# Edge loop of a graph-attention layer: steering numbers of a group kept in registers, and a closing loop that waits by five tiles

## What was changed

A second table, `plan`, holds in consecutive words what a group needs: its lowest tile, the number of tiles it covers, and the flag. VectorE loads the three words in one instruction when it first meets the group (in `seek`), TensorE two of them (in `turn_maxima`), into registers of which there are six sets, chosen by the group's place in the ring of six; the later helpers of the same group take them from there, three to four rounds long. The loads of the paths for a flag or a number above one (`beyond`) are as they were. In the closing loop the wait for all 25 scaled own rows becomes a wait in each round for the rows of that round.

```diff
@@
+            plan = sb(st, "plan", [1, NG * 4], I32)
@@ tensor
+                spans = [pe.alloc_register(f"pe_spans{k}") for k in range(SLOTS6)]
+                redo = pe.alloc_register("pe_redo")
...
-                def turn_maxima(x):
-                    many = named(pe, limits, x, 2)
+                def turn_maxima(x, s6):
+                    pe.load([spans[s6], redo], plan[0:1, bass.ds(x * 4 + 1, 2)])
+                    many = pe.snap(redo, min_val=1, max_val=2)
...
-                def give_am(g, s, s2):
-
-                    many = named(pe, ranges, g, NT)
+                def give_am(g, s, s2, s6):
+
+                    many = pe.snap(spans[s6], min_val=1, max_val=NT)
...
                 def sum_group(g, s, s6):
-                    many = named(pe, ranges, g, NT)
+                    many = pe.snap(spans[s6], min_val=1, max_val=NT)
...
@@ vector
-                done(dve.tensor_scalar(lim[:, :, 2], down[:], 1.0, None, ALU.add))
+                pl, ra = (t[:].rearrange("p (g f) -> p g f", f=4) for t in (plan, ranges))
+                done(dve.tensor_copy(pl[:, :, 0], ra[:, :, 0]), wait=False)
+                done(dve.tensor_copy(pl[:, :, 1], ra[:, :, 2]), wait=False)
+                done(dve.tensor_scalar(pl[:, :, 2], down[:], 1.0, None, ALU.add))
...
+                lows, spans, redos = ([dve.alloc_register(f"dve_{n}{k}") for k in range(SLOTS6)]
+                                      for n in ("low", "spans", "redo"))
+
+                def low_of(s6):
+                    return dve.snap(lows[s6], min_val=0, max_val=NT - 1)
+
+                def spans_of(s6):
+                    return dve.snap(spans[s6], min_val=1, max_val=NT)
+
+                def redo_of(s6):
+                    return dve.snap(redos[s6], min_val=1, max_val=2)
...
-                def seek(x, s, s2):
-
-                    many = named(dve, limits, x, 2)
+                def seek(x, s, s2, s6):
+
+                    dve.load([lows[s6], spans[s6], redos[s6]], plan[0:1, bass.ds(x * 4, 3)])
+                    many = redo_of(s6)
...
                 def merge(m, c, i):
 
-                    many = named(dve, limits, m, 2)
-                    lo = lowest(dve, ranges, m, NT)
+                    many = redo_of(c)
+                    lo = low_of(c)
...
-                def window_am(g, s, s3):
-
-                    many = named(dve, ranges, g, NT)
-                    lo = lowest(dve, ranges, g, NT)
+                def window_am(g, s, s6):
+
+                    many = spans_of(s6)
+                    lo = low_of(s6)
...
                 def weigh(g, s, s6):
-                    many = named(dve, ranges, g, NT)
+                    many = spans_of(s6)
...
-                def add(g, s):
-                    lo = lowest(dve, ranges, g, NT)
+                def add(g, s, s6):
+                    lo = low_of(s6)
...
-                dve.wait_ge(s_own, NT)
 
                 with dve.Fori(0, NT // NORM) as i:
+                    dve.wait_ge(s_own, i * NORM + NORM)
                     for k in range(NORM):
```

More of the change, by code:

```diff
@@ L1536, in step @@
                     if there(g):
-                        give_am(g, s, at(m, c, i, -1, 2)[1])
+                        give_am(g, s, at(m, c, i, -1, 2)[1], at(m, c, i, -1, SLOTS6)[1])
                     if there(m + 1):
-                        turn_maxima(m + 1)
+                        turn_maxima(m + 1, at(m, c, i, 1, SLOTS6)[1])
                     if there(m + 2):
@@ L1660, in seek @@
                     with dve.If(many > 1):
-                        lo = lowest(dve, ranges, x, NT)
+                        lo = low_of(s6)
                         w = dve.snap(redone)
@@ L1686, in merge @@
                 def merge(m, c, i):
-                    many = named(dve, limits, m, 2)
-                    lo = lowest(dve, ranges, m, NT)
+                    many = redo_of(c)
+                    lo = low_of(c)
                     with dve.If(many > 1):
                         flying = [(m + d, (c + d) % SLOTS3) for d in (-3, -2) if there(m + d)]
-                        los = [lowest(dve, ranges, g, NT) for g, _ in flying]
+                        los = [low_of((c + d) % SLOTS6) for d in (-3, -2) if there(m + d)]
                         w = dve.snap(shrunk)
@@ L1743, in window_am @@
                             w = dve.snap(gave)
-                            dve.tensor_scalar(left[:], drow[s3][:], -float(P), node_id[:, bass.ds(b, 1)],
+                            dve.tensor_scalar(left[:], drow[s][:], -float(P), node_id[:, bass.ds(b, 1)],
                                               ALU.add, ALU.is_equal).then_inc(s_lT, 1)
@@ L1813, in step @@
                     if there(before):
-                        window_am(before, at(m, c, i, -1, SLOTS3)[1], at(m, c, i, -1, SLOTS3)[1])
+                        window_am(before, at(m, c, i, -1, SLOTS3)[1], at(m, c, i, -1, SLOTS6)[1])
                     if there(after):
-                        seek(after, at(m, c, i, 1, SLOTS3)[1], at(m, c, i, 1, 2)[1])
+                        seek(after, at(m, c, i, 1, SLOTS3)[1], at(m, c, i, 1, 2)[1], at(m, c, i, 1, SLOTS6)[1])
                     if there(m):
@@ L1822, in step @@
                     if there(m - 3):
-                        add(m - 3, at(m, c, i, -3, SLOTS3)[1])
+                        add(m - 3, at(m, c, i, -3, SLOTS3)[1], at(m, c, i, -3, SLOTS6)[1])
                     if there(before):
```

## What the kernel has to compute

```python
x = x + _L0_gnn_ref(_layernorm(x), W_self, W_neigh, src, dst)
x = x + _L0_ffn_ref(_layernorm(x)[None], ...)[0]
x = x + _L1_gnn_ref(_layernorm(x), edge_index, W, att_src, att_dst, bias)
x = x + _L1_ffn_ref(_layernorm(x)[None], ...)[0]

def _gat_forward(x, edge_index, W, att_src, att_dst, bias):      # HEADS = 4, C = 64
    h = (x @ W).reshape(n, HEADS, C)
    src = concatenate([edge_index[0], loop]); dst = concatenate([edge_index[1], loop])
    a_src = einsum('nhc,hc->nh', h, att_src); a_dst = einsum('nhc,hc->nh', h, att_dst)
    logits = leaky_relu(a_src[src] + a_dst[dst], 0.2)
    ex = exp(logits - segment_max(logits, dst)[dst])
    alpha = ex / (segment_sum(ex, dst)[dst] + 1e-16)
    out = segment_sum(alpha[:, :, None] * h[src], dst)
    return relu(out.reshape(n, HEADS * C) + bias)
```

## Baseline

| | us |
|---|---|
| time before, median of 3 runs (2287.16 to 2289.48) | 2288.47 |
| the profiled execution's own time | 2292.01 |
| its span | 2289.6 |
| TensorE busy in the span | 1325.6 (58%) |
| VectorE busy | 1101.7 (48%) |
| GpSimd busy | 882.9 (39%) |
| ScalarE busy | 543.2 (24%) |
| rows weighted, L1779, 49 times, first and last start | 1319.0, 1948.5 |
| VectorE busy between 1600 and 1850 us | 157.50 of 250 |
| TensorE busy between 1600 and 1850 us | 155.19 of 250 |

### One profiled run, no edit

How to read it: one execution, slowest core, us unless ns; L and a number is a source line. 1 busy time by engine, 2 the same in 40 slices (tenths; PEclk the granted TensorE clock), 3 DMA queues, 4 the chain that set the end, 5 groups by cost and what they waited for, 6 DMA issues and landing times. The chain is left out here.

```text
span 2289.6 us, 30732 instructions
## 1 busy us (share of the span) xinstructions
PE 1325.6 (58%) x6300; PEld 1092.7 (48%) x6301; DVE 1101.7 (48%) x3336; ACT 543.2 (24%) x1474; POOL 882.9 (39%) x1059
## 2 busy tenths in 40 slices
PE   1644565565643469999303466666665666108994
PEld 0223444454433448888202355555555555007993
DVE  4884212212232553333467566666666666582225
ACT  0110000000001242222001244444444444403331
POOL 0007777777740012222450575555555550000000
PEclk9776767767675569999656777777777777558997
DMA  2003333333328201111221454444444441001001
GB/s 79 27 28 102 105 105 105 105 106 105 105 69 311 74 20 60 57 57 58 66 69 37 140 150 122 127 118 117 125 118 117 121 124 32 0 2 45 0 0 56
DMA packets 102309, 192.58 MB, mean 84 GB/s; under 512 B 19454, under 2 KB 56313, under 8 KB 102174
## 3 DMA queue, kind: packets, MB, share of 16 engines
q0 software_dynamic: 42816, 117.78, 18.6%
q1 hardware_dynamic: 47038, 56.81, 7.8%
q10 hardware_dynamic: 12320, 16.78, 2.1%
HBM read 168.43 MB, written 22.85 MB: 84 GB/s over the span
## 5 line engine op out<-in xcount | busy, mean ns | idle before, releaser
L447 PE MATMUL banks<-G,S 128*128 128x257 f32 (+1 forms) x1568 | 497.1, 486 | 243.6 <-DMA G<-t_neigh,src_i 178.9
L447 PEld LDWEIGHTS banks<-G,S 128*128 128x128 f32 x1568 | 388.6, 255 | 341.9 <-issue 155.1
L419 POOL DMA_INDIRECT G<-t_gat,src_i x392 | 371.5, 948 | 294.8 <-PE banks L447 138.0
L419 POOL DMA_INDIRECT G<-t_neigh,src_i x392 | 372.4, 950 | 289.9 <-ACTq L459 170.9
L1481 PE MATMUL banks<-ident,a_rep 128*128 128x128 f32 x784 | 179.9, 422 | 154.9 <-ACT a_rep L1431 154.9
L1481 PEld LDWEIGHTS banks<-ident,a_rep 128*128 128x128 f32 x784 | 166.7, 323 | 159.5 <-ACT a_rep L1431 142.8
L455 DVE SCALAR_TENSOR_TENSOR acc<-banks,turn_low,acc 128x257 f32 (+1 forms) x98 | 47.7, 487 | 401.5 <-PE banks L447 366.5
L166 ACT ACTIVATE rstd<-rstd 128x25 f32<-128x25 f32 x6 | 1.4, 225 | 694.7 <-DVE rstd L159 694.7
L2027 POOL COPY xin_g<-XN 128x256 f32 (+1 forms) x25 | 9.8, 395 | 328.7 <-PE banks L2044 164.5
L1033 ACT ACTIVATE hT_f<-banks,B1T 128x128 f32<-128x128 f32 x232 | 72.7, 364 | 204.8 <-PE banks L984 204.8
L964 POOL COPY ti<-token 128x1 int32 x58 | 10.5, 182 | 286.2 <-DVE xT_f L1057 145.3
(11 more groups left out here) (330 smaller groups left out, 2027.2 us busy)
## 6 DMA issues: line engine op xcount, KB each, us to landing
W<-in_L_ffn_w ACTq DMA_DIRECT2D x2, 8192.0 KB, 38.6
srow<-t_slot SPq DMA_DIRECT2D x49, 256.0 KB, 3.8
drowb<-t_rel SPq DMA_DIRECT2D x49, 256.0 KB, 3.3
t_moe<-yout SPq DMA_DIRECT2D x58, 128.0 KB, 1.8
G<-t_neigh,src_i POOLq DMA_INDIRECT x392, 2.7
G<-t_gat,src_i POOLq DMA_INDIRECT x392, 3.5
t_gat<-HL SPq DMA_DIRECT2D x25, 130.0 KB, 1.9
t_neigh<-HS SPq DMA_DIRECT2D x25, 128.0 KB, 1.7
```

Source lines behind the costliest of these rows:

```text
L419: pool.indirect_dma_start(into[s][:, k * pitch:k * pitch + width], None, table, bass.IndirectOffsetOnAxis(ap=src_i[:, g * GT + k:g * GT + ...
L447: mm = pe.matmul(bank[:, 0:width], S[:, k * P:(k + 1) * P], rows_[:, k * width:(k + 1) * width], start=(k == 0), stop=(k == GT - 1))
```

## Timing with the edit

The edit saved 4.1% of the run time.

The changed kernel takes 2196.03 us (median of 4 runs, 2193.51 to 2197.71) against 2288.97 us: a ratio of 0.9591, 95% interval 0.9574 to 0.9607, or 92.9 us less. The profiled span fell from 2289.6 to 2193.6 us. Between the first and the last weighting of rows (L1779 before, L1798 after; 49 of them, 48 rounds) the time fell from 629.6 to 551.8 us, so 77.8 of the 96 us of span lie in the edge loop. The change goes a little further than the shortened diff: the paths for a set flag read their tiles from the registers too, and only the loops for a number above one keep their loads. Those paths for a flag didn't run here (neither trace has an operation on their tiles `far_min` and `shrink_w`).

The account below looks back on a forecast made before the run. VectorE was taken to set the pace in the second graph layer's edge loop, its round falling from about 12.7 to 11.1 us. Savings of 49 + 29 + 4 + 18 less 5 and 5 make 90 us: 2199 us, range 2168 to 2240.

Parts of the forecast that it names:

- The two loads before the window of look-ups, 49 us: VectorE's gap before L1730, 1.29 us each: both loads go, 0.25 stays, about 1.04 x 47 = 49 us saved.
- The load before the addition, 29 us: VectorE's gap before L455, 0.72 us each: its one load goes, 0.1 is left for met waits, 29 us saved.
- The load that is kept, 5 us dearer: VectorE's gap before L1610 keeps its load, now of three registers: 0.1 us added each, 5 us.
- it costs as much as three loads: VectorE's load of three registers is as dear as three loads: still faster, at about 2250 us.
- The turns of the loop, 4 us: Turns of the edge loop: 4 us allowed as saved.
- The closing loop, 18 us: VectorE's 18.4 us wait for the last scaled row: no second wait after the first five tiles, 18 us saved.
- TensorE ends last in slow rounds, 5 us back: TensorE's chain from logits back to logits, about 10 to 11.3 us, ends last only in slow rounds: 5 us given back.
- The slower side: tighter rounds granted less clock: Spread and sums take about 9.5 us together every round: rounds of 13.2 us, 2296 us; chance slower 0.02.

## Review

### Why the prediction was right, and where its account was not

The prediction gave 2199 us, 90 us less, and 2196 us was measured, 92.9 less. The main cause is what it said in general: VectorE paces the edge loop, and its sequencer, which works off the loads and hands VectorE its operations, kept it waiting with loads of single words. Five of them put back together (one of the weighting, two of the merge, two of the window of look-ups) cost 57.7 us, the sixth, before the addition to the accumulator, 26.4 us, and TensorE's loads put back cost nothing (2196.41 against 2196.03 us). The rest is the closing loop's wait: put back alone, it cost 16.5 us.

Point by point:

- **The two loads before the window of look-ups, 49 us. The size of the gap held, the step failed.** The prediction took the gap of 1.29 us in front of the window's first operation for the price of the two loads that stand in it, and gave no term to the three loads ahead of them, of the weighting and the merge, unless its 4 us at the turns are meant for them. The gap did go, from 60.5 to 7.1 us in all. But with the two loads put back alone it stayed at 0.17 us in most rounds and the kernel took only 10.5 us more; with the three ahead of them put back as well it was 1.35 us in a usual round, and the kernel took 57.7 us more. The three put back alone cost 19.5 us. The gap was the end of a row of five loads. In a round of the kernel before, the sequencer needed 4.4 us from the start of the first of them (1610.0 us) to the end of the fifth (1614.4), with the branches and pauses between them, and VectorE's additions and weighting covered 3.1 us of it (1609.8 to 1612.9). Outside the turns two or three of the loads fit under that work, five don't. So neither group has a price of its own: the window's two cost 10.5 us without the other three and 38.2 us (57.7 less 19.5) behind them.
- **The load before the addition, 29 us.** The gap fell from 34.0 to 2.3 us, and with this load alone put back the kernel took 26.4 us more. Here the sequencer has nothing but operations of 0.2 us to run ahead of. The step held.
- **The load that is kept, 5 us dearer.** The gap before the minima rose from 50.3 to 54.7 us, 4.4 us. The load of three words takes 749 ns against 303, but most of the register work of 190 ns and the assertion of 23 ns behind the old load are gone. The step held. The prediction's case that it costs as much as three loads didn't come.
- **The turns of the loop, 4 us.** Rounds with a turn fell by 2.26 us, the others by 1.61; six times the difference is 3.9 us. The number came out, but the prediction drew it from no row, and turns of kernels with the same loads on VectorE differ by up to 0.4 us, 2.4 us over six turns: that it came so near is luck.
- **The closing loop, 18 us. The step held.** With the registers kept and the single wait put back the kernel took 16.5 us more by the medians, 14.9 by the ratios to before. In the traces 29.2 us lie between the last weighting and the closing loop before and 11.1 after. The wait of 18.4 us became 1.0 us in two pieces, and the loop's rounds of five tiles rose from about 7.3 to 7.45 us with a wait at the head of each.
- **TensorE ends last in slow rounds, 5 us back.** VectorE's waits for the spread and the look-ups rose from 22.1 to 27.8 us together, 5.7 us, so the number came out, but not where the prediction had it: this step failed, and the number is luck. The longest single wait, for a spread, went from 8.3 to 10.2 us, and the two last groups, where the pipeline drains, account for 8.2 of the 9.8 us of waits for look-ups before and 8.6 of the 12.0 after; rounds in the middle of the loop lost less than 2 us in them. The two rows before, beside 15.8 and 12.0 us after (L1484, L1507):

```profile
DVE off L1610 <- PE banks L1481: 12.3, 4, 8.3
DVE am_e L1766 <- PE banks L1503: 9.8, 3, 5.8
```

- **The slower side: tighter rounds granted less clock.** It didn't come. In the stretch of 1365 to 1600 us the mean granted clock rose from 0.75 to 0.79 of full speed while TensorE was busy 161.9 instead of 144.6 of 235 us.

The two stretches, before and after (length, then busy time of TensorE's matmuls and weight loads, VectorE, ScalarE and GpSimd, granted clock, DMA share, GB/s):

```profile
1365.00:1600.00 235.00, 144.63 (x730) 128.50 (x728) 149.65 (x512) 104.06 (x248) 136.02 (x144) 0.75 0.45 123
```

```profile
1365.00:1600.00 235.00, 161.86 (x855) 143.26 (x855) 169.86 (x587) 120.73 (x289) 159.13 (x168) 0.79 0.50 141
```

The total came out well although its largest term named only two of the five loads, because the change removes the whole row: the gaps in the trace of the kernel before give their sum rightly as long as nothing of the row stays. In that, too, there is luck: nothing in the prediction would have told a change that leaves the three loads ahead in place from one that doesn't, and with them in place the window's two are worth 38.2 us and not 49.

### What to carry to other kernels

A gap put down to "issue" isn't the price of the loads that stand in it: it is what the sequencer is behind at that place, and the loads, branches and register work since its last stop all go into it. Count them from the last wait against the work that the engine has in its queue over the same stretch; what a few of them are worth depends on which others stay (two of them 10.5 us or 38.2 us here). One load in front of which VectorE had only short operations (26.4 us) cost more than three (19.5 us) or two (10.5 us) that VectorE's longer work covered. On TensorE, which doesn't set the pace here, three loads of a round cost nothing (2196.41 against 2196.03 us).

### What the runs showed of the hardware that was not expected

- The time of a register load grows with its words: on VectorE from 303 ns for one to 749 for three, on TensorE from 301 for one to 534 for two, so 220 to 235 ns for each further word.
- A round with a turn of the loop's body takes 15.14 us against 10.99, and the difference depends on the loads in the body in a way that doesn't add: with one load of the weighting more it was 16.11 us, with two of the window 16.72, with three of the weighting and the merge 17.10, with all five only 16.09. Six turns make 6 to 12 us of the differences between these runs. Kernels with the same loads on VectorE scatter by 0.4 us there (15.14, 15.37 and 15.53).
- What a turn costs is silence of VectorE's sequencer. Behind the branch of the loop (L72) it has no record for 2.9 to 4.3 us in every kernel. In the changed kernel, and in every run but the one with all five loads, a second silence of 1.9 to 2.9 us follows in the merge; the kernel before and the one with all five loads don't have it, which fits the cheap turn with all five, but isn't the whole account: without a second silence the turn of the kernel before is 4.8 us above its usual round, and with all five loads 3.8. Loads behind the silences find nothing in VectorE's queue: with the window's two back, its gap is 1.55 us at a turn and 0.17 otherwise. What the sequencer waits for in the silences stays open. One turn of the changed kernel, 1606.9 to 1613.5 us:

```profile
L72 DVEq COMPARE_BRANCH  x1: 56/56/56, 1607.1 to 1607.1; - x1
L72 DVEq FUSED_REGOPS  x1: 104/104/104, 1610.5 to 1610.5; - x1
...
L1709 DVEq COMPARE_BRANCH  x1: 56/56/56, 1610.6 to 1610.6; - x1
...
L1737 DVEq FUSED_REGOPS  x1: 53/53/53, 1613.2 to 1613.2; - x1
```

- The granted clock of TensorE rose as its gaps became shorter, from 0.75 to 0.79 of full speed in the stretch of 1365 to 1600 us, where its busy time rose from 144.6 to 161.9 us; with the five loads back it was 0.76, at 151.5 us busy. Why it does so stays open.
